# Two attention layers on eight cores: stationary probabilities and folded mask weights in the first, half runs for every quarter of the second

### Which function is being tuned?

```python
# first block, CI = 64
phi    = w_phi @ x + b_phi;  theta = w_theta @ x + b_theta;  g = w_g @ x + b_g   # 64 x 1024 each
attn   = softmax(theta.T @ phi, axis=-1)                                         # 1024 x 1024
x1     = w_mask @ (attn @ g.T).T + b_mask + x                                    # 128 x 1024
# second block, CK = 16
q = w1b @ relu(w1a @ x1 + b1a) + b1b;  k = w2b @ relu(w2a @ x1 + b2a) + b2b      # 16 x 1024 each
S      = softmax(q.T @ k, axis=-1)
out    = x1 + x1 @ S.T
```

### What does the change do?

- Theta and phi come from one 128-wide weight instead of two doubled ones; the maxima's scores read `theta_max` and `phi_one`, whose 65th row carries the maxima or ones.
- The g weights are multiplied with the mask weights at the start; g is 128 wide, with a column of ones. In the first layer the probabilities are stationary, as in the second. The sum over the probabilities on GpSimd, the denominator matmuls, the mask matmul and the spread of the norms go.
- The first layer's result stands with pixels in the rows (`v_val`); a transpose (`turn`) makes `x1`. The output stays turned, and the host turns it back; a turned x is loaded as well.
- Three `nat` banks become two; they hold the scores and the spread maxima alone. Two `acc` banks alternate between runs, two `post` banks take the small products.
- The order of the second layer is new; its first scores stand in the last quarter of the first.

```diff
-WARM_UP = 8
+WARM_UP = 12
-RUNS_1 = [(4, 0), (5, 0), (4, 1), (5, 1), (6, 0), (7, 0), (6, 1), (7, 1)]
+RUNS_1 = [(4, 0), (5, 0), (6, 0), (4, 1), (5, 1), (7, 0), (6, 1), (7, 1)]
...
 for t in range(QUARTERS):
+    b = t - 1
+    STEPS += [("st", t, 0)] + ([("values", b, UNITS - 1)] if t else []) + ["nat", "nat"]
+    STEPS += [("st", t, 1), ("values", t, 0), "nat", "nat"] + ([("turn", b)] if t else [])
+    STEPS += [("combine", t + 1, 0)] if t < QUARTERS - 1 else [("combine", 4, 0), ("combine", 5, 0)]
+    STEPS += [("st", t, 2), ("values", t, 1)] + ([("conv", b)] if t else [])
+    STEPS += [("negmax", 4, 0) if t == QUARTERS - 1 else ("negmax", t + 1, 0)]
+    STEPS += [("st", t, 3), ("values", t, 2)] + ([("k", b), ("q", b)] if t else [])
+    STEPS += [("negmax", 5, 0)] if t == QUARTERS - 1 else []
 STEPS += [
+    ("st", 4, 0), ("values", 3, 3), "nat",
+    ("st", 4, 1), ("values", 4, 0), ("turn", 3), "nat", ("combine", 6, 0),
+    ("st", 5, 0), ("conv", 3), ("values", 4, 1), ("negmax", 6, 0),
+    ("st", 5, 1), ("values", 5, 0), ("k", 3),
+    ("st", 6, 0), ("values", 5, 1), ("q", 3), "nat", "nat", ("combine", 4, 1),
+    ("st", 6, 1), ("values", 6, 0), "nat", "nat", ("negmax", 4, 1), ("combine", 5, 1),
+    ("st", 4, 2), ("values", 6, 1), "nat",
+    ("st", 4, 3), ("values", 4, 2), ("negmax", 5, 1), "nat", ("combine", 7, 0),
+    ("st", 5, 2), ("values", 4, 3), "nat",
+    ("st", 5, 3), ("values", 5, 2), ("negmax", 7, 0), "nat", ("combine", 6, 1),
+    ("st", 7, 0), ("values", 5, 3), "nat",
+    ("st", 7, 1), ("values", 7, 0), ("negmax", 6, 1), "nat", ("combine", 7, 1),
+    ("st", 6, 2), ("values", 7, 1),
+    ("st", 6, 3), ("values", 6, 2), ("negmax", 7, 1),
+    ("st", 7, 2), ("values", 6, 3),
+    ("st", 7, 3), ("values", 7, 2), ("values", 7, 3)]
...
-        nat = [pb(f"nat{n}") for n in range(3)]
+        nat = [pb(f"nat{n}") for n in range(2)]
         st = [pb(f"st{n}") for n in range(2)]
-        acc = pb("acc")
-        row = pb("row")
-        post = pb("post")
+        acc = [pb(f"acc{n}", (P, 2, QUART)) for n in range(2)]
+        post = [pb(f"post{n}") for n in range(2)]
...
+            def fold():
+                mm(post[ring][:, 0:P], w_value[:, W_G:W_G + P], w_value[:, W_MASK:W_MASK + P], start=True, stop=True)
+                mm(post[ring][:, P:2 * P], bias(B_G, slice(0, VALUE_ROWS)).to_broadcast([VALUE_ROWS, P]),
+                   w_value[:, W_MASK:W_MASK + P], start=True, stop=True).then_inc(made["fold"], 1)
...
             def values(t, u):
-                        last = mm(acc[i * CI:(i + 1) * CI, :QUART], g_val[:, 2 * u + i, :], probs[t, u][:, i, :],
-                                  start=starts, stop=stops)
+                value = g_val if t < QUARTERS else v_val
+                        last = mm(sums_of(n, c), probs[t, u][:, i, chunk(c)], value[:, 2 * u + i, :],
+                                  start=clears, stop=u == units[-1] and i == 1, skip_group_check=True)
...
+            def finish(t):
+                vec.reciprocal(rden[:, t, :], sums[:, :, P]).then_inc(rden_ready, 1)
+                for i in range(2):
+                    vec.scalar_tensor_tensor(v_val[:, 2 * t + i, :P], sums[:, i, :P], rden[:, t, i:i + 1],
+                                             xt_bias[:, 2 * t + i, :], ALU.mult, ALU.add).then_inc(x1t_ready, 1)
...
+            def weigh(t):
+                        vec.scalar_tensor_tensor(both[n][:, i, :], sums_of(RUN[t, 1], i), factor[:, n, 1, i:i + 1],
+                                                 first[n][:, i, :], ALU.mult, ALU.add).then_inc(both_ready, 1)
+                    vec.reciprocal(inverse[:, n, of_chunks], both[n][:, of_chunks, P]).then_inc(inverse_ready, 1)
+                        vec.scalar_tensor_tensor(res[n][:, i, :], both[n][:, i, :P], inverse[:, n, i:i + 1],
+                                                 v_val[:, 2 * n + i, :P], ALU.mult, ALU.add).then_inc(res_ready, 1)
...
-            act.dma_start(w[:, :W_CONV], weights[:, :W_CONV]).then_inc(proj_loaded, 16)
+            act.dma_start(w_first[:, :], first_weights).then_inc(first_loaded, 16)
```

More of the change, by code:

```diff
@@ L29 @@
 CHUNKS = N // P
[L32 to L35, removed]
+W_FIRST = P
+B_PROJ, B_CONV, B_Q, B_K, B_G, B_K_LATE, B_Q_LO, IS_LO = range(W_FIRST, W_FIRST + 8)
+FIRST_COLS = W_FIRST + 8
+W_G, W_MASK = 0, P
+VALUE_ROWS, VALUE_COLS = CI + 1, 2 * P
+W_CONV, W_Q, W_K = 0, P, 2 * P
+LATE_COLS = 3 * P
 MAX_ROW_0 = CI
 MAX_ROWS_1 = (0, GROUP)
-G_FIRST = 5
-WARM_UP = 8
@@ L54 @@
+RUNS = [(t, 0) for t in range(QUARTERS)] + RUNS_1
+RUN = {run: n for n, run in enumerate(RUNS)}
+COPIED = [run for run in RUNS_1 if run[1] == 0]
+WEIGHED = [run for run in RUNS_1 if run[1] == 1]
+NAT = [(0, c, h) for q in range(0, CHUNKS, 2) for h in range(2) for c in (q, q + 1)]
+NAT += [(1, 2 * (t - QUARTERS) + i, h) for t, h in RUNS_1 for i in range(2)]
 STEPS = []
 for t in range(QUARTERS):
-    last_but_one, last = t == QUARTERS - 2, t == QUARTERS - 1
-    before = [t - 1] if t else []
-    two_before = [t - 2] if t > 1 else []
@@ L59 @@
[L59 to L64, removed]
@@ L92 @@
-HASTY = QUARTERS - 1
+    "nat": ["max"], "negmax": ["place"], "st": ["exp"], "values": ["close"], "turn": ["copy_x1"],
+    "conv": ["hid", "hid_lo"], "k": ["k_hi", "k_lo"], "q": ["q_hi", "q_lo"]}
 count = 4
@@ L96, with order, run_of, attention_program @@
         STEPS[n], count = ("nat", count), count + 1
[L97 to L123, removed]
+STEPS = [part for step in STEPS for part in [step] + [(name, *step[1:]) for name in FOLLOWERS.get(step[0], [])]]
+def order(name):
+    return {step[1:]: n for n, step in enumerate(s for s in STEPS if s[0] == name)}
+ST = order("st")
+NEGMAX = {(0, 0): 0, **{run: n + 1 for run, n in order("combine").items()}}
+SPREAD = [(0, 0), *order("negmax")]
+NAT_RING = [("nat", n) for n in range(4)] + [("negmax", 0, 0)] + [s for s in STEPS if s[0] in ("nat", "negmax")]
+NAT_RING = {use: n % 2 for n, use in enumerate(NAT_RING)}
+POST_RING = ["fold", "g0", "g1"] + [s for s in STEPS if s[0] in ("turn", "conv", "k", "q")]
+POST_RING = {use: n % 2 for n, use in enumerate(POST_RING)}
+def run_of(t, u):
+    if t < QUARTERS:
+        return (t, 0), range(UNITS)
+    h = u // (UNITS // 2)
+    return (t, h), range(h * UNITS // 2, (h + 1) * UNITS // 2)
+def attention_program(nc, x, x_turned, first_weights, value_weights, late_weights, out):
     f32, f32r = mybir.dt.float32, mybir.dt.float32r
@@ L260, in chunk, with proj, bias, placed @@
             return slice(c * P, (c + 1) * P)
-        def pool_sum(t, n):
-            return pool_sums_ready, POOL_SUMS.index((t, n)) + 1
-        def copied(runs_done):
-            return runs_done + max(runs_done - QUARTERS, 0)
+        def proj(start, stop):
+            bank = acc[start // HALF].rearrange("p a b -> p (a b)")
+            return bank[:, start % HALF:start % HALF + stop - start]
+        def bias(column, rows=slice(0, P)):
+            return w_first[rows, column:column + 1]
+        def placed(t, h):
+            return negmax_placed[t, h], 1
+        def max_row(t, h):
+            return (theta_max, MAX_ROW_0) if t < QUARTERS else (q, MAX_ROWS_1[h])
+        def acc_left(n):
+            t, h = RUNS[n]
+            if t < QUARTERS:
+                return x1t_ready, 2 * t + 2
+            if h == 0:
+                return acc_copied, COPIED.index((t, h)) + 1
+            return both_ready, 2 * WEIGHED.index((t, h)) + 2
+        def sums_of(n, c):
+            if (n, c) == (len(RUNS) - 1, 1):
+                return post[0][:, :P + 1]
+            return acc[n % 2][:, c, :P + 1]
+        def theta_piece(t):
+            return min(t, 2) + 1
         block = ctx.enter_context(nc.Block())
@@ L293, in take @@
                 left[:] = given_up
-            def projection(n):
-                stage, start, stop = PIECES[n]
-                for h in range(start // HALF, -(-stop // HALF)):
-                    pe.wait_ge(x_loaded[h], 16)
-                if proj_banks[n] is post:
-                    take(post_left, *projection_left(n))
-                c0 = W_THETA if stage == "theta" else W_PHI
-                mm(proj_banks[n][:, :stop - start], w[:, c0:c0 + P], x_sb[:, start:stop],
-                   start=True, stop=True).then_inc(made[stage], 1)
@@ L323, in nat_scores, with g_values @@
+            def g_values(h):
+                ring = POST_RING[f"g{h}"]
+                pe.wait_ge(fold_ready, 1)
+                take(post_left[ring], (g_ready, h + 1))
+                for i in range(CHUNKS // 2):
+                    last = mm(post[ring][:, chunk(i)], x_sb[:, chunk(h * CHUNKS // 2 + i)], w_gm[:, :], start=True, stop=True)
+                last.then_inc(made["g"], 1)
             def nat_scores(n):
                 layer, c, h = NAT[n]
-                bank = RING["nat", n]
@@ L326, in nat_scores @@
-                take(nat_left[bank], (part_max_ready, n + 1))
+                ring = NAT_RING["nat", n]
```

(170 more changed lines are left out.)

494 lines of the change are left out of this document (203 added, 291 removed).

### Where does the old version spend its time?

The page is one execution under the profiler, slowest core; times in us unless marked ns, Lnnn a source line. Parts: engine busy times, 40 slices in busy tenths (PEclk is TensorE's granted clock), DMA queues, the critical chain, the costliest instruction groups (busy, mean ns, idle before and its releaser), DMA issues.

```text
span 80.6 us, 1375 instructions; the slowest of 8 cores (77.4 to 80.6 us)
## 1 busy us (share of the span) xinstructions
PE 72.4 (90%) x460; PEld 56.1 (70%) x460; DVE 45.7 (57%) x112; ACT 45.1 (56%) x103; POOL 20.8 (26%) x28
## 2 busy tenths in 40 slices
PE   4939979999999999999999997699989999999920
PEld 4925348856666756776766676398979999999910
DVE  0000269696276099838243878757656498961770
ACT  0702434727855626766864419887886484786310
POOL 5200000023756750675084000000532000415000
PEclk9999999999999999999999999999999999999999
DMA  0781000000000000000000000000000000012003
GB/s 0 163 264 47 0 0 0 0 0 0 0 8 0 0 0 0 0 0 4 8 0 0 4 0 0 0 0 0 0 8 0 0 0 0 0 65 72 1 4 127
DMA packets 1302, 1.56 MB, mean 19 GB/s; under 512 B 272, under 2 KB 912, under 8 KB 1296
## 3 DMA queue, kind: packets, MB, share of 16 engines
q1 hardware_dynamic: 864, 1.05, 4.0%
q10 hardware_dynamic: 432, 0.43, 2.1%
HBM read 0.96 MB, written 0.52 MB: 18 GB/s over the span
## 4 chain that ended last, share of the span: by engine, by line
PE 78%; ACT 7%; DMA 7%; DVE 4%; issue 2%
PE nat L340 11%; PE acc L399 11%; PE acc L412 9%; PE row L412 8%; DMA w<-w_dram 7%; PE st L374 5%; PE st L375 4%; PE st L378 4%; PE nat L349 4%; PE st L302 4%; PE post L302 3%; PE row L426 2%; PE post L454 2%; PE row L313 2%; ACT hid_f L515 2%; ACT hid L515 2%
## 5 line engine op out<-in xcount | busy, mean ns | idle before, releaser
L616 DVE TENSOR_REDUCE part_max<-nat 128x1 f32<-128x512 f32 x32 | 21.0, 685 | 8.0 <-PE nat L340 7.9
L520 ACT ACTIVATE probs<-st 128x512 f32<-128x512 f32 x32 | 19.0, 597 | 10.2 <-PE st L375 6.0
L770 POOL TENSOR_SCALAR first<-acc_q,factor 128x129 f32<-128x129 f32 x8 | 4.8, 615 | 26.1 <-ACT factor L545 26.1
L761 POOL TENSOR_TENSOR sums<-probs,probs 128x512 f32<-128x512 f32 x4 | 5.3, 1313 | 23.3 <-ACT probs L520 23.3
L399 PE MATMUL acc<-probs,g_val 128*64 128x256 f32 x64 | 10.4, 405 | 0.0
L412 PE MATMUL acc<-v_val,probs 128*128 128x129 f32 x64 | 9.9, 277 | 0.0
L412 PE MATMUL row<-v_val,probs 128*128 128x129 f32 x64 | 9.8, 275 | 0.0
L374 PE MATMUL st<-theta,phi 128*128 128x256 f32 x32 | 9.8, 326 | 0.0
L761 POOL TENSOR_TENSOR sums<-sums,probs 128x512 f32<-128x512 f32 x7 | 8.9, 1275 | 3.2 <-ACT probs L520 2.9
L412 PEld LDWEIGHTS acc<-v_val,probs 128*128 128x128 f32 x64 | 8.6, 190 | 0.1
L412 PEld LDWEIGHTS row<-v_val,probs 128*128 128x128 f32 x64 | 8.4, 192 | 0.0
(11 more groups left out here) (103 smaller groups left out, 106.1 us busy)
## 6 DMA issues: line engine op xcount, KB each, us to landing
x_sb<-x_dram SPq DMA_DIRECT2D x2, 256.0 KB, 5.4
out_dram<-res SPq DMA_DIRECT2D x4, 128.0 KB, 1.8
w<-w_dram ACTq DMA_DIRECT2D x1, 288.0 KB, 5.8
w<-w_dram ACTq DMA_DIRECT2D x1, 128.0 KB, 5.4
bias<-bias_dram ACTq DMA_DIRECT2D x1, 5.0 KB, 5.7
```

What stands on the lines that cost most here:

```text
L520: run(probs[t, u][:, :, :], st[n % 2][:, :].rearrange("p (m n) -> p m n", m=2), ACT.Exp).then_inc(probs_ready, 1)
L616: vec.reduce_max(part_max[:, layer, c, h:h + 1], nat[RING["nat", n]][:, :], AX.X, negate=False).then_inc(part_max_ready, 1)
L761: gp.tensor_tensor(sums[t, n][:, :, :], before[:, :, :], probs[t, n + 1][:, :, :], ALU.add).then_inc(pool_sums_ready, 1)
L770: gp.tensor_scalar(first[n][:, i, :], acc_q[n][:, 0, i, :], factor[:, n, 0, i:i + 1], None, ALU.mult).then_inc(first_ready, 1)
```

### What were the times without the change?

| | before |
|---|---|
| three runs, us | 80.76, 82.67, 83.46 (median 82.67) |
| span of the profiled execution, slowest core, us | 80.6 |
| spans of the other cores, us | 77.4 to 79.0 |
| TensorE matmul busy, us (instructions) | 72.4 (460) |
| VectorE, ScalarE, GpSimd busy, us | 45.7, 45.1, 20.8 |
| share of the chain of waits on TensorE | 78% |
| maxima, 128x512, count and mean | 32, 685 ns |
| TensorE busy from 46 to 50 us, from 50 to 60 us | 3.50, 8.91 |
| granted TensorE clock | 1.00 in every slice |

### What did the forecast say?

The prediction took TensorE to bound the kernel, busy 72.4 of 80.6 us. TensorE work, ends and idleness summed to -6.3 us; +1.5 us of stalls left -4.8 us, giving 77.0 us from 82.67 us, range 73.8 to 80.5.

### Faster or slower?

Slower: a run takes 2.5% more time than it did.

The changed kernel is slower: the ratio to the kernel before is 1.025, with a 95% interval of 1.021 to 1.029. The medians of 20 runs each are 82.75 us (82.44 to 83.59) and 82.70 us (80.76 to 83.92). Three of the 20 runs of the kernel before took 80.76 to 80.88 us and the other 17 took 82.4 us or more; the ratio compares the first three alone with the changed kernel. So the changed kernel is slower than the kernel before at its best, and takes as long as it in an ordinary run.

What follows compares the result with a forecast made beforehand.

Steps and rivals of the forecast that it cites:

- First-layer values with the probabilities stationary cost 0.89 instead of 0.58 us a unit: First-layer values on TensorE: eight records a unit, 0.89 us instead of 0.58 us, so +5.0 us over 16 units.
- The denominators, the mask, the norms' spread and the transposes back go: TensorE: denominator matmuls about 2.7 us, mask 4 x 0.43, norms' spread and transposes 4 x 0.22 each; together 6.2 us removed.
- TensorE's work by 3.1 us less: Net of work added and removed on TensorE: 5.4 - 8.5 = -3.1 us.
- Two score banks instead of three, four stalls of 0.4 us, +1.5 us: Second layer: with two score banks, also taking spread maxima, some four stalls of about 0.4 us, so +1.5 us.
- The start, -0.7 us for less weight, and -2.3 us for half the projections: First projection waits for some 70 KB instead of 288 KB, perhaps -0.7 us; one theta-phi weight halves projections, about 2.3 us.
- the 16 wider records of g: Making the wider g on TensorE: 16 records as before, claimed to cost nothing visible.
- The end, -1.0 us: From the last values matmul to the end, 4.1 us before: without transposes and the chain behind them, about -1.0 us.
- The idleness between 46 and 60 us closes: Earlier second-layer scores and six units using half the keys should close 1.5 of 1.6 us of TensorE idleness.
- From 82.67 us to 77.0 us: Whole kernel: net -4.8 us on 80.6 us; from the median of 82.67 us, 77.0 us expected.

### Why was the prediction wrong?

The forecast was 77.0 us, faster; the kernel became slower by 2.5%, measured against the best runs of the kernel before. The main cause is idle time of TensorE in the second layer, and the half clock that it brings. Between 54 and 74 us TensorE stood idle for 3.4 us where it had been 0.3 us, and on four of eight cores the granted clock then fell to 1.2 GHz for 3.4 us, from 57.9 or 58.5 us on, which costs them about 1.7 us more (80.7 to 81.1 us against 79.0 to 79.5 us). With the idle time from 54 to 58 us filled by seven matmuls that do nothing else, the kernel took 81.5 us instead of 82.75; with one small product moved out of the way there 80.85 us; with the maxima of the second layer over half their columns 80.0 us.

Point by point:

- **First-layer values with the probabilities stationary cost 0.89 instead of 0.58 us a unit.** Right: 0.89 us in the trace, +5.0 us over 16 units.
- **The denominators, the mask, the norms' spread and the transposes back go.** Right; no such record is left. VectorE and GpSimd also do less (42.3 for 45.7 us, 11.4 for 20.8 us); no run shows what that is worth.
- **TensorE's work by 3.1 us less.** Right in the sum: without the warming records it was busy for 63.6 us on a core at full clock, and for 67.0 us before.
- **Two score banks instead of three, four stalls of 0.4 us, +1.5 us.** This is the step that failed most. The mechanism was named, its size was not: 3.4 us of idleness between 54 and 74 us, 3.1 us more than before. A bank is not held for the 0.685 us of a reduction but until VectorE comes to it, and VectorE works in order: the weighing, 1.4 us, or a wait of 1.0 us for the last queries stood ahead. Also 1.1 us of the idleness are turned scores that wait for their maxima to be placed, which the forecast did not price. Moving the weighing one maximum later took the waits of scores behind maxima there from 1.6 to 0.2 us, but those for the placing rose from 1.1 to 1.6 us; halving the maxima took 1.0 us off all these waits. The order of the second layer changed together with the banks, and no run had the new order with three banks, so how the 3.1 us divide between the two is not shown.
- **The clock.** Left out of the sum. It was at 1.00 in every slice of the page before, and I took that as given; its fall in the second layer stood for 1.3 to 1.7 us of the loss. The four cores without the fall had the same idle time, so idleness of this size makes the fall possible, not certain; with eight cores, and the time that of the slowest, one is enough. In each of the 20 runs one to five cores took 80.3 us or more. The Trainium skill, page "TensorE: Matmul & The Clock Gate", section "A second HAM failure mode: psum-queue depth-cycling", tells of short idle spells between groups of matmuls that make the clock swing between its two levels while PSUM banks are cycled. The trace agrees: no spell in this stretch was above 0.7 us, and the level fell to one half.
- **The start, -0.7 us for less weight, and -2.3 us for half the projections.** Mis-sized, and read from an unusual core. I took 5.42 us of waiting and 1.41 us for a piece of the projections from the slowest core; the same piece took 0.86 us on the others, and six cores started at 4.6 to 5.1 us. Against that slowest core the first turned scores came 0.7 to 1.2 us earlier (13.5 to 14.0 for 14.65 us), not 3.0; against most cores (11.5 to 12.7 us) they came later. Three things took the gain. TensorE is warmed with 24 records instead of 16, and the projections start at 5.2 to 6.3 us. From there to the first turned scores a core at full clock needs 7.5 us, where 6.9 us were enough on the core compared: the projections ahead of the scores shrink from 2.5 to 1.9 us, but the third score waits 0.55 us for one of two banks, the product of g and mask weights and its copy, with a wait of 0.35 us, stand ahead of g, and the 16 wider records of g, priced at nothing, take 2.0 us for 1.7, where ten of the 16 had run while maxima were awaited. And on the four cores that started first, at 5.2 to 5.3 us, the clock fell to half, from 10.7 to 11.1 us on and for 3.4 us, so that they need 8.6 to 8.7 us. With 8 warming matmuls the first turned scores came at 11.8 to 13.0 us without such a fall in the profiled execution, but the runs scattered (81.38 to 84.88 us). What brings the fall in the start is open.
- **The end, -1.0 us.** Mis-sized: from the last values matmul to the end 4.4 us became 3.7 us on the cores compared. The transposes are gone, but the two halves are weighed one after the other.
- **The idleness between 46 and 60 us closes.** Wrong: it went between 46 and 54 us and came back between 54 and 58 us, 1.4 us, since the second half runs still need all keys and then a chain of scores, maxima, spread and placing.
- **From 82.67 us to 77.0 us.** The sum doesn't give this time: 82.67 less 4.8 is 77.9 us. Also, 82.67 us holds a late core. In the profiled execution of the kernel before, 80.6 us long, one core was 1.6 us behind the next; in 12 of 14 later runs of that kernel some core took 80.2 us or more, and in the two without one the time was 80.3 and 80.5 us. The forecast gave no term to this.

From the first turned scores to the last values a usual core took 61.8 us before and 61.7 us after at full clock. TensorE was busy for 60.0 us of it before and for 57.5 us after, so 2.6 us of its work did go, and its idle time rose from 1.8 to 4.2 us: the gain was spent on stalls. The half clock (to 63.5 us) and the later start turned it into a loss. With the last queries and the weighing moved later and 8 warming matmuls the kernel took 79.98 us, and seven of its cores 76.0 to 76.9 us in the profiled execution. Not tried: a third score bank, for which no bank was free.

The Trainium skill, page "Perfetto Trace Analysis", section "Optimization Strategy", says that the same gap repeating on the engine that should be saturated can mean too few buffers. The two waits of 0.68 and 0.67 us at 66.54 and 70.43 us are such a pair, but moving the weighing one maximum later, with both banks as they were, removed them; here the order on VectorE was the nearer cause.

### What carries over to other kernels?

When a change takes away a buffer, price the hold until the consuming engine gets to it, with all that stands ahead in that engine's order, and not by the length of the consuming instruction. When TensorE was busy without a break, new idle spells cost twice: themselves, and a possible fall of the clock behind them; look at the granted clock core by core. And read the start from a usual core as well as from the slowest one: here the waits and the lengths of the slowest core's start were its own. Then ask in how many runs some core is as late, since the time is that of the slowest.

### What did the runs show of the hardware?

Matmuls of zeros that nothing waits for, put into 1.4 us of idleness, made the kernel 1.26 us faster, by keeping the granted clock at full. The fall came 0.2 to 0.7 us after the last of the idle spells, when TensorE was busy again, and halved the clock for 3.4 us: a unit of values with 1.06 us of records at 63.22 us had 1.80 us at 60.40 us. It struck four of eight cores running the same program with the same waits. With 1.0 us of idleness in those 4 us instead of 1.4 us it struck none of the eight. A mean clock over a whole core can mislead: with the weighing moved later one core read 0.952, partly by a fall behind its last matmul, and took 79.8 us, while a core of the changed kernel read 0.979 and took 80.9 us.
